# Sending pair 1 of octets 3 and 5 over the DMA transpose, with GpSimd parting and joining its words

### What is the reference?

```python
# x: (8, 1024, 256) f32, adj: (1024, 1024) int32, about 1 in 64 set; per batch element:
def attention(h, adj, Wq, bq, Wk, bk, Wv, bv, Wo, bo):      # 8 heads of 32
    q, k, v = (split_heads(h @ W.T + b) for W, b in ((Wq, bq), (Wk, bk), (Wv, bv)))
    scores = einsum('bhqd,bhkd->bhqk', q, k) / sqrt(32)
    scores = where((adj == 0)[None, None], -inf, scores)
    out = einsum('bhqk,bhkd->bhqd', softmax(scores), v)
    return merge_heads(out) @ Wo.T + bo

def graph_layer(x, adj, W, b):
    mi, mj = x @ W[:, :256].T, x @ W[:, 256:].T
    return adj.sum(axis=1)[None, :, None] * (mi + b) + einsum('ij,bjo->bio', adj, mj)

x = layernorm(x + attention(x, adj, ...))
x = layernorm(x + graph_layer(x, adj, ...))
```

### Which lines change?

Pairs 26 (octet 3, pair 1) and 42 (octet 5, pair 1) become parted pairs: their second halves are no longer transposed by TensorE nor copied by VectorE. GpSimd parts each unit's words out of the ring slot and later joins the turned words, SyncE issues their transposes after those of pair 2 (units 28, 29 and 44, 45) and before that pair's gather copies. The gather copies of every crossed pair become two with 128 rows read and 64 written each, in place of four with 64 of each. No line of any other engine's work changes; which PSUM bank a transposed half falls in follows from the new list.

```diff
@@ constants @@
-PARTED, PLACE = (18, 20), 2
+PARTED, PLACE = (18, 20, 26, 42), 2
@@ the gather of a crossed pair, SyncE @@
-            for part in range(2):
-                eng.dma_start(words[part * BLOCK:(part + 1) * BLOCK, slot, word, :, :, :], halves[word:P:2, slot, part * KEYS:(part + 1) * KEYS, :, :]).then_inc(landed[slot], 16)
 ...
-                    sp.wait_ge(gathered[slot], (slot_uses(t) - 1) * 64)
+                    sp.wait_ge(gathered[slot], (slot_uses(t) - 1) * 32)
 ...
-                for word in range(2):
-                    gather_word(sp, t, word, gathered)
+                slot = slot_of(t)
 ...
+                for part in range(2):
+                    sp.dma_start(words[part * BLOCK:(part + 1) * BLOCK, slot, :, :, :, :].rearrange("p w k u n -> p (w k u n)"),
+                                 halves[:, slot, part * KEYS:(part + 1) * KEYS, :, :].rearrange("p m u n -> p (m u n)")).then_inc(gathered[slot], 16)
@@ join of a crossed pair, GpSimd @@
-                pool.wait_ge(gathered[slot_of(t)], slot_uses(t) * 64)
+                pool.wait_ge(gathered[slot_of(t)], slot_uses(t) * 32)
@@ GpSimd's order @@
                 odd, even = 2 * p + 3, 2 * p + 4
+                part(OCT * odd + PLACE)
                 guard_cols(2 * p + 2)
                 scale_bias(p)
                 join(odd, 0)
 ...
                 find_edges(odd)
+                join_parted(OCT * odd + PLACE)
                 deviation(p)
                 join(odd, 1)
-
+                if even < OCTETS:
+                    part(OCT * even + PLACE)
 ...
                     find_edges(even)
+                    join_parted(OCT * even + PLACE)
                     join(even, 1)
```

More of the change, by code:

```diff
@@ L426, in cross @@
                 if slot_uses(t) > 1:
-                    sp.wait_ge(gathered[slot], (slot_uses(t) - 1) * 64)
+                    sp.wait_ge(gathered[slot], (slot_uses(t) - 1) * 32)
                 sp.dma_start_transpose(halves[:, slot, :, t % 2, :], ring[:, t % RING, HALF:N].bitcast(U16)).then_inc(crossed[t % RING], 16)
             def gather_words(t):
-                for word in range(2):
-                    gather_word(sp, t, word, gathered)
+                slot = slot_of(t)
+                if pair_of(t) == 0:
+                    for i in range(2):
+                        sp.wait_ge(early_crossed[i], 16)
+                for unit in (t, t + 1):
+                    sp.wait_ge(crossed[unit % RING], crossings(unit) * 16)
+                if pair_of(t) >= SLOTS:
+                    sp.wait_ge(joined, 2 * (pair_of(t) - SLOTS + 1))
+                for part in range(2):
+                    sp.dma_start(words[part * BLOCK:(part + 1) * BLOCK, slot, :, :, :, :].rearrange("p w k u n -> p (w k u n)"),
+                                 halves[:, slot, part * KEYS:(part + 1) * KEYS, :, :].rearrange("p m u n -> p (m u n)")).then_inc(gathered[slot], 16)
             for h in range(HG):
```

### What does the profiler show before the change?

How to read it: one execution, slowest core, us unless ns; L and a number is a source line. 1 busy time by engine, 2 the same in 40 slices (tenths; PEclk the granted TensorE clock), 3 DMA queues, 4 the chain that set the end, 5 groups by cost and what they waited for, 6 DMA issues and landing times. The chain is left out here.

```text
span 199.1 us, 4098 instructions; the slowest of 8 cores (196.4 to 199.1 us)
## 1 busy us (share of the span) xinstructions
PE 186.3 (94%) x1464; PEld 138.2 (69%) x1464; DVE 138.9 (70%) x283; ACT 142.7 (72%) x266; POOL 89.9 (45%) x137
## 2 busy tenths in 40 slices
PE   8779999999999999999999999999999999999970
PEld 8557787876767566756677576657767775899970
DVE  0042968598999869898996769999577841352683
ACT  1233679898998999979998597999859791012452
POOL 1246557478410599355544404654450499330000
PEclk9997999999999999999999999999999999999995
DMA  5987999998799998452755577477546309950022
GB/s 63 298 142 164 213 213 147 263 234 237 161 246 232 274 173 169 123 105 77 137 147 137 89 84 155 135 109 162 141 69 158 105 7 244 312 180 2 0 109 105
DMA packets 35907, 30.48 MB, mean 153 GB/s; under 512 B 26064, under 2 KB 28048, under 8 KB 35760
## 3 DMA queue, kind: packets, MB, share of 16 engines
q1 hardware_dynamic: 31056, 19.15, 42.9%
q0 software_dynamic: 3968, 10.16, 22.8%
q10 hardware_dynamic: 864, 0.92, 1.5%
HBM read 12.52 MB, written 1.05 MB: 68 GB/s over the span
## 5 line engine op out<-in xcount | busy, mean ns | idle before, releaser
L834 DVE CUSTOM_DVE_ANT_0 ring<-scores,mask 128x1024 f32<-128x1024 f32 x64 | 76.9, 1211 | 5.9 <-PE scores L1101 5.7
L703 ACT ACTIVATE ring<-ring,low 128x1024 f32<-128x1024 f32 x64 | 73.4, 1147 | 5.6 <-DVE low L834 5.5
L1088 PE MATMUL bank<-ident,ring 128*128 128x128 f32 x424 | 65.2, 278 | 2.4 <-ACT probsT L688 1.5
L1088 PEld LDWEIGHTS bank<-ident,ring 128*128 128x128 f32 x424 | 48.7, 140 | 24.0 <-issue 13.3
L1101 PE MATMUL scores<-k_stack,q_stack 128*128 128x512 f32 x128 | 54.8, 463 | 0.4 <-DVE low L834 0.4
L688 ACT ACTIVATE probsT<-bank 128x512 f32<-128x512 f32 x64 | 37.9, 592 | 7.4 <-PE bank L1088 6.2
L1076 PE MATMUL pv<-probsT,v_rows 128*32 128x256 f32 x440 | 34.0, 385 | 0.1
L858 DVE COPY probsT<-bank 128x512 f32<-128x512 f32 x34 | 23.3, 686 | 5.2 <-PE bank L1088 5.0
L545 POOL COPY probsT<-k_parts 128x1024 uint16<-128x1024 uint16 x18 | 20.3, 1156 | 11.8 <-DMA k_parts<-xT_sb 11.8
L1101 PEld LDWEIGHTS scores<-k_stack,q_stack 128*128 128x128 f32 x128 | 22.4, 190 | 1.8 <-DVE low L834 1.4
L1076 PEld LDWEIGHTS pv<-probsT,v_rows 128*32 128x32 f32 x440 | 13.3, 109 | 10.3 <-issue 4.8
(11 more groups left out here) (105 smaller groups left out, 247.7 us busy)
## 6 DMA issues: line engine op xcount, KB each, us to landing
k_parts<-xT_sb SPq DMA_DIRECT2D x36, 128.0 KB, 2.9
q_stack<-adjT_dram POOLq DMA_DIRECT2D x4, 512.0 KB, 5.8
k_stack<-adjT_dram POOLq DMA_DIRECT2D x4, 512.0 KB, 10.6
mask<-adj_dram POOLq DMA_DIRECT2D x6, 256.0 KB, 8.1
k_stack<-k_parts SPq DMA_DIRECT2D x8, 128.0 KB, 3.4
k_stack<-k_parts POOLq DMA_DIRECT2D x8, 128.0 KB, 3.4
rows<-x_dram SPq DMA_DIRECT2D x1, 1024.0 KB, 12.4
xT_sb<-xT_dram SPq DMA_DIRECT2D x3, 256.0 KB, 6.5
```

The lines of the kernel that those rows point to most:

```text
L703: act.activation(ring[:, e % RING, :], ring[:, e % RING, :], ACT.Exp, bias=low[:, e:e + 1], scale=-1.0, accum_out=sums[:, e // OCT % 2, e ...
L834: nc.vector.tensor_tensor_reduce(ring[:, e % RING, :], scores[:, e % 2, :], mask[:, query_tile(e), :], -SCALE, 3e38, ALU.add, ALU.min, low ...
L1088: mm = nc.tensor.transpose(banks[bank][:, c * P:(c + 1) * P], ring[:, t % RING, k * P:(k + 1) * P], ident[:, :])
```

### How fast was the old version?

| | |
|---|---|
| Three timed runs, slowest core | 217.53 us median, 201.59 to 218.86 |
| Profiled execution's own time | 201.22 us |
| Span of the profiled core | 199.1 us (cores: 196.4 to 199.1) |
| TensorE busy | 186.3 us, 94% of the span |
| VectorE, ScalarE, GpSimd busy | 70%, 72%, 45% |
| 80 to 90 us (about the turns of units 26, 27) | PE 9.59, DVE 9.30, ACT 8.83, POOL 4.55 us busy of 10 |
| 110 to 120 us (about those of 42, 43) | PE 9.60, DVE 6.46, ACT 7.86, POOL 2.25 us busy of 10 |
| Granted TensorE clock, mean of the core | 0.981 (1.00 from 60 to 160 us) |

### What happened to the run time?

Slower: a run takes 1.8% more time than it did.

The kernel became slower: 204.51 us median after, 201.59 us before (medians of five timed runs each), a ratio of 1.0179 with a 95% interval of 1.0122 to 1.0235. The ratio is worth about 3.6 us of the kernel before's 201.

What follows compares the result with a forecast made beforehand. TensorE was taken to set the pace where the change acts, VectorE and ScalarE close behind. 1.76 us gained minus 0.4 given back was about 1.3 us: from 201.6 to 200.3 us, range 198.6 to 217.5 us.

Steps and rivals of the forecast that it cites:

- That the 16 transposes are at most 1.76 us, priced at 0.44 us for four: TensorE's chain about units 26, 27, 42, 43: four transposes fewer a unit, 0.44 us per four, at most 1.76 us gained.
- That 0.4 us is given back, for GpSimd's later work and for ScalarE's limit: Octet 3: new joins ahead of rstd, and ScalarE close behind TensorE, counted together as 0.4 us off the gain.
- The merged gather carries the same bytes, and no wait of TensorE hangs on it today: Gather copies of crossed pairs: the merging carries the same bytes, no TensorE wait depends on it; no cost was counted.
- That the added transposes could cost only through rstd and pair 2's join: Octet 3: transposes may land after 4.7 us; rstd about a microsecond later, within slack; join due before about 100.9 us.
- The prediction's strongest way to the other side: Both octets: late transposes make rstd and pair 2's join slip; VectorE and TensorE stand 1.5 us each time, 203 us.
- GpSimd's price: GpSimd gains four partings and four joins, near 1.16 us each, about 9 us in all, into idle time.

### Why was the prediction wrong?

**Main cause.** The change sends four more DMA transposes and makes the gather copies twice as large on the one SyncE queue that also carries the transposes out of the ring. Those then land late, and VectorE, which may not write a ring slot before its transpose has landed, waited 3.3 to 6.5 us in all on the cores of the changed kernel, where it had waited 0 to 1.1 us; TensorE's wait for VectorE rose from 0.4 to 0.8 us to 1.5 to 2.9. The whole kernel took 1.0179 of before. The parts are measured on the stretch from the masking of unit 24 to that of unit 56 (of 64), 70.05 us before and 72.65 after. The four transposes: with the new pairs parted, the old gather kept and those four left out the stretch took 69.85 us, with them 71.5, so they cost 1.6 us. The larger copies: with them alone the stretch took 71.6 us, 1.55 us more than before, and the kernel 1.0079 of before (1.0019 to 1.0139); on top of the parting they added 1.15 us. Alone they acted in two ways: around unit 36 VectorE waited 1.3 to 1.6 us for the ring's transpose, and ahead of unit 52 the later gather put GpSimd's join beside VectorE's two normalisings, which took 2.2 to 2.5 us on five of the eight cores where they had taken 1.3 to 1.6. Without the four transposes and the larger copies the change would still have won next to nothing (0.9986 of before, 0.9935 to 1.0037), because what TensorE was relieved of was given back elsewhere.

**That the 16 transposes are at most 1.76 us, priced at 0.44 us for four**: too low. The chain of the kernel before has 0.44 us for four in some places and 0.59 to 0.66 in others. With the new pairs parted, the steps of units 24 to 31 and of 44 to 46 took 1.2 and 1.0 us less on every core, 2.2 us in all.

**That 0.4 us is given back, for GpSimd's later work and for ScalarE's limit**: too little by far, and the term behind it was put at nothing. Which PSUM bank a transposed half falls in follows from the list of pairs. With the longer list the second halves of units 38 and 54 fall in the bank of their own first half, and TensorE waits 0.46 us each time for ScalarE's copy. That made units 40 to 41 and 56 to 57 take 0.6 us longer each on every core of the kernels with the new pairs, 1.2 us in all, half of it behind unit 56 and so outside the stretch above. From unit 24 to unit 63 the kernel with the new pairs parted but without their transposes took 87.45 us against 87.05 before: 2.2 us won, 1.2 us lost to the bank order, and about 1.4 us lost at the units that VectorE masks right behind its normalising. There its two normalisings took 1.7 to 2.1 us beside GpSimd's joins, before unit 52, where they had taken 1.3 to 1.6. How the 1.4 us divide was not taken apart.

**"The merged gather carries the same bytes, and no wait of TensorE hangs on it today"**: this is the step that failed most plainly. The bytes are the same, but a copy of 256 KB took 5.4 us to land and one of 128 KB 2.9 to 3.2, a whole gather took 6.0 us from its first issue to its last landing in place of 5.0 with the larger copies alone, and the DMA share in the stretches 130 to 140 and 140 to 150 us rose from 0.76 and 0.49 to 1.01 and 1.02. That TensorE doesn't wait for the gather is true and beside the point: the ring's transposes are issued right behind it. In the changed kernel the pair of octet 4 was issued at 91.99 us and landed 6.08 us later, and VectorE stood for 2.50 us.

**That the added transposes could cost only through rstd and pair 2's join**: wrong place. rstd, GpSimd's small operation that VectorE's normalising needs, began 0.4 us later than before, counted from unit 24, and the join 0.9 us later. The prediction had rstd about a microsecond later, within its slack, and that much held: nobody waited for either. (Both serve octet 3 but run while units of octet 4 are masked.) The four transposes hit a third user, the next octet's ring slots. I had asked whether the new transposes land in time for their own join, and not what they push back: octets 3 and 5, where the work was moved, gained, and octets 4 and 6 lost 1.1 and 1.9 us with the parting alone. The prediction's strongest way to the other side was of this kind, late transposes with VectorE and TensorE standing for 1.5 us twice, 203 us. That its size was about right is luck, since it went through another wait.

**GpSimd's price**: right in size, 9 us forecast and 8.9 measured, and it fell into idle time of GpSimd. That it costs VectorE nothing was not right, as said above.

**The size of a copy, not its shape**: with 128 KB copies, whether cut by rows or by keys, the stretch took 70.05 us. With 256 KB copies, whether written in runs of 4 KB or 2 KB, it took 71.6 and 71.5. Why two copies of 256 KB keep the queue busier than four of 128 KB stays open; no trace here shows the single DMA engines. The Trainium skill, DMA: Bandwidth & Descriptors, section Rules for kernel authors, advises to coalesce many small transfers into one large one, and calls those under 64 KB mostly overhead. The copies here were above that already. Going from 128 to 256 KB, from SBUF to SBUF and on a queue shared with transposes, cost time, and the measurement decides.

### What carries over to other kernels?

Work moved off the busiest engine onto a DMA queue is paid for by what is issued behind it: list what the same queue carries next, and who may not go on until that has landed, even where nobody waits for the new transfer itself. "Same bytes in fewer copies" isn't free by itself; read the time to landing and the queue's share of the engines, and try the cut alone. When an octet gains where the change acts, read the next one too: gains of 1.2 and 0.4 us here came back as losses of 1.1 and 1.9 us. And where a list also decides which buffer each piece of work gets, compare the order of the buffers before and after: here that alone cost 0.6 us twice.

### What did the runs show of the hardware that was not expected?

- A copy from SBUF to SBUF of 256 KB landed in 5.4 us and one of 128 KB in 2.9 to 3.2 us on the same queue. For the same 512 KB, two of the first took 6.0 to 6.1 us from the first issue to the last landing and four of the second 5.0 to 5.3 (medians, with the parting as before). With the first form the queue's share of the DMA engines was 52.9 to 57.0% over all cores, with the second 42.5 to 49.4%, for the same 19.15 MB.
- VectorE's normalising of 128x256 f32, two operations, took 0.73 us (0.40 us for one alone) while GpSimd was idle and 2.12 us while GpSimd copied; single ones went up to 1.32 us in the kernel before. This is the Trainium skill's shared port pair (SBUF — State Buffer, SBUF: two separate sides), which VectorE in some modes and GpSimd hold by turns for a whole instruction, and the trace agrees. It didn't make the changed kernel slower: all its normalisings took 0.40 to 0.41 us, since its joins fell elsewhere.
